# A sparse two-layer graph kernel: the order of a panel's stages on each engine

**Trace summary.** The page is one execution under the profiler, slowest core; times in us unless marked ns, Lnnn a source line. Parts: engine busy times, 40 slices in busy tenths (PEclk is TensorE's granted clock), DMA queues, the critical chain, the costliest instruction groups (busy, mean ns, idle before and its releaser), DMA issues.

```text
span 379.7 us, 7977 instructions
## 1 busy us (share of the span) xinstructions
PE 236.3 (62%) x2674; PEld 198.0 (52%) x2674; DVE 222.1 (58%) x964; ACT 116.1 (31%) x309; POOL 169.5 (45%) x180
## 2 busy tenths in 40 slices
PE   6996233167394855948558198780566977769630
PEld 2895132166393845938548095550354755547430
DVE  2232525547769798788988987647324665434330
ACT  3142131211213514435135344044312432433211
POOL 0000005738128275283753838200677777777600
PEclk9998555555576665766758589786689698988955
DMA  7999999999999999999931213000123133332201
GB/s 230 427 420 314 419 420 427 396 425 415 391 401 416 417 413 395 420 414 401 404 111 44 51 37 83 6 28 24 38 51 82 51 82 84 76 82 75 77 1 32
DMA packets 28387, 86.19 MB, mean 227 GB/s; under 512 B 4034, under 2 KB 16835, under 8 KB 20163
## 3 DMA queue, kind: packets, MB, share of 16 engines
q1 hardware_dynamic: 10418, 69.44, 44.8%
q0 software_dynamic: 4608, 9.74, 9.6%
q10 hardware_dynamic: 13330, 6.62, 6.2%
HBM read 79.37 MB, written 6.42 MB: 226 GB/s over the span
## 4 chain that ended last, share of the span: by engine, by line
DMA 29%; PE 19%; POOL 17%; DVE 14%; issue 13%; ACT 2%; ACTq 1%; DVEq 1%; SPq 1%; POOLq 0%
DMA s_ring<-adj_cols 18%; POOL s_gathered L350 17%; DMA s_gathered<-scaled_rows,s_idx 6%; PE s_ps_att L511 5%; DMA s_gathered<-table_rows,s_idx 4%; PE s_ps_att L572 2%; PE s_ps_att L432 2%; PE s_ps_words L442 1%; DMA s_w_sb<-w_t 1%; DVE s_top L785 1%; PE s_ps_edge L423 1%; PE s_ps_slot L453 1%; DVE s_spread L864 1%; PE s_ps_slot L423 1%; DVE s_stats L1021 1%
## 5 line engine op out<-in xcount | busy, mean ns | idle before, releaser
L350 POOL DMA_INDIRECT s_gathered<-table_rows,s_idx x72 | 70.4, 977 | 139.2 <-DMA table_rows<-s_table 59.2
L350 POOL DMA_INDIRECT s_gathered<-scaled_rows,s_idx x72 | 69.8, 969 | 49.4 <-DVE s_idx L1073 27.8
L395 PE MATMUL s_ps_words<-s_pack_w,s_ring 128*128 128x9 bf16 x1024 | 32.5, 168 | 34.1 <-DMA s_ring<-adj_cols 32.3
L395 PEld LDWEIGHTS s_ps_words<-s_pack_w,s_ring 128*128 128x128 bf16 x1024 | 29.6, 102 | 38.7 <-DMA s_ring<-adj_cols 33.9
L572 PE MATMUL s_ps_att<-s_select,s_gathered 128*128 128x256 f32 (+1 forms) x144 | 33.2, 383 | 20.0 <-DMA s_gathered<-scaled_rows,s_idx 20.0
L572 PEld LDWEIGHTS s_ps_att<-s_select,s_gathered 128*128 128x128 f32 x144 | 26.4, 211 | 28.7 <-DMA s_gathered<-scaled_rows,s_idx 25.6
L511 PE MATMUL s_ps_att<-s_gathered,s_select 128*128 128x132 f32 x240 | 39.1, 337 | 1.0 <-DVE s_gathered L972 1.0
L511 PEld LDWEIGHTS s_ps_att<-s_gathered,s_select 128*128 128x128 f32 x240 | 37.7, 247 | 2.0 <-DVE s_gathered L972 2.0
L453 PE MATMUL s_ps_slot<-s_by_slot,s_select 128*128 128x64 f32 x240 | 31.9, 298 | 2.3 <-DVE s_by_slot L907 2.3
L453 PEld LDWEIGHTS s_ps_slot<-s_by_slot,s_select 128*128 128x128 f32 x240 | 31.4, 215 | 2.5 <-issue 2.5
L317 POOL TENSOR_SCALAR s_select<-s_cst,s_edge_data 128x256 f32<-128x256 f32 (+1 forms) x32 | 29.2, 928 | 0.3
(11 more groups left out here) (149 smaller groups left out, 466.5 us busy)
## 6 DMA issues: line engine op xcount, KB each, us to landing
s_ring<-adj_cols SPq DMA_DIRECT2D x64, 1024.0 KB, 7.8
table_rows<-s_table ACTq DMA_DIRECT2D x4, 544.0 KB, 13.4
scaled_rows<-s_scaled ACTq DMA_DIRECT2D x8, 256.0 KB, 2.5
out<-s_result ACTq DMA_DIRECT2D x8, 256.0 KB, 2.4
s_gathered<-table_rows,s_idx POOLq DMA_INDIRECT x72
s_gathered<-scaled_rows,s_idx POOLq DMA_INDIRECT x72, 2.5
s_cst<-consts SPq DMA_DIRECT2D x1, 213.0 KB, 2.5
s_w_sb<-w ACTq DMA_DIRECT2D x1, 64.0 KB
```

The lines of the kernel that those rows point to most:

```text
L350: pool.indirect_dma_start(out=gathered[:, half, c, 0:width], out_offset=None, in_=source, in_offset=bass.IndirectOffsetOnAxis(ap=idx[:, ha ...
L395: ins = nc.tensor.matmul(ps_words[:, bank, place * GROUP:(place + 1) * GROUP], lhsT=values[:, b, j * P:(j + 1) * P, 1], rhs=pack_w[:], sta ...
```

**Timings so far.**

- median of 3 runs: 379.43 us (378.0 to 381.46)
- profiled execution: time / span: 381.54 us / 379.7 us
- granted TensorE clock, mean: 0.72
- VectorE busy: 222.1 us (58%)
- TensorE busy: 236.3 us (62%)
- GpSimd busy: 169.5 us (45%)
- ScalarE busy: 116.1 us (31%)

**Computes.**

```python
def layer0(H, A, W, a_l, a_r):            # 4 heads of 32
    Wh = (H @ W.T).reshape(n, 4, 32)
    e = score_l[:, :, None] + score_r.T[None, :, :]    # scores of Wh with a_l, a_r
    e = where(e >= 0, e, 0.2 * e)
    e = where((A + eye)[:, None, :] > 0, e, -inf)
    alpha = softmax(e, axis=2)
    return elu(einsum('nhm,mhd->nhd', alpha, Wh))

def layer1(X, A, W, b):
    A2 = A + 2 * eye
    dis = rsqrt(sum(A2, axis=1))
    return relu((A2 * dis[:, None] * dis[None, :]) @ X @ W.T + b)

x = layernorm(x + layer0(x, adj, ...))
x = layernorm(x + layer1(x, adj, ...))
```

**Modification.**

- The helper `pipeline` (peeled turns, a loop of two turns, drain turns) is gone; each engine has its turns written out by a Python loop, in both layers.
- Attention and moments of panel q-2 stand in turn q, behind `index` of q and `slot` of q-1; what needs the deviation (`centre`) is in the next turn, and ScalarE scales and stores panel q-3. The pipeline so has four stages.
- `weigh` and `place` are interleaved with `find`; the selections (`pick`) are a part of their own ahead of `index`, and `slot` is interleaved with `index`.
- On TensorE `hand_out` of q stands ahead of `add_up` of q-2, `slots` of q-1 behind it, and `pack` of panel q+1 is spread between them.
- On ScalarE the edge exponent (`edge_probs`) stays between the first distance and the others; the scaling and store are ahead of the distances, `keep` and the ELU exponent behind them, and `words` of q+1 near the end of the turn.
- The drain is written out, with warming matmuls in other places (14, 8 and 4).

```diff
-        def pipeline(eng, turn, stages):
-
-
-
-            peeled = 4 if stages > 1 else 2
-            for q in range(peeled):
-                turn(q, q % 2, [k for k in range(stages) if q - k >= 0])
-            with eng.Fori(peeled // 2, PANELS // 2) as u:
-                for half in range(2):
-                    turn(2 * u + half, half, list(range(stages)))
-            for q in range(PANELS, PANELS + stages - 1):
-                turn(q, q % 2, [k for k in range(stages) if q - k < PANELS])
...
+                pe.wait_ge(vec_find, FIND * q + FIND)
+                pe.wait_ge(vec_place, PLACE * q + PLACE)
...
-            def turn(q, half, now):
-                past = 1 - half
+            for k in range(LOADS):
+                pack(0, k)
+            for q in range(PANELS):
+                half, past = q % 2, (q + 1) % 2
 
                 def some(loads):
-                    if 0 in now:
+                    if q + 1 < PANELS:
                         for k in loads:
-                            pack(q, k)
-                last = isinstance(q, int) and q > PANELS
-                if 3 in now:
-                    if last:
-                        pe.wait_ge(words_summed, WBANKS * PANELS)
-                    slots(q - 3, past)
-                    if last:
-                        keep_warm(14)
-                some(range(0, 4))
-                if 1 in now:
-                    firsts(q - 1)
-                if 3 in now:
-                    shifts(q - 3, past)
-                    if last:
-                        keep_warm(4)
-                some(range(4, 6))
-                if 1 in now:
-                    hand_out(q - 1, past)
-                some(range(6, LOADS))
-                if 3 in now:
-                    add_up(q - 3, past)
-            pipeline(pe, turn, 4)
+                            pack(q + 1, k)
+                firsts(q)
+                some(range(0, 2))
+                if q >= 2:
+                    shifts(q - 2, half)
+                some(range(2, 4))
+                hand_out(q, half)
+                if q >= 2:
+                    add_up(q - 2, half)
+                some(range(4, 5))
+                if q >= 1:
+                    slots(q - 1, past)
+                some(range(5, LOADS))
+            pe.wait_ge(words_summed, WBANKS * PANELS)
+            shifts(PANELS - 2, 0)
+            add_up(PANELS - 2, 0)
+            keep_warm(14)
+            slots(PANELS - 1, 1)
+            keep_warm(8)
+            shifts(PANELS - 1, 1)
+            keep_warm(4)
+            add_up(PANELS - 1, 1)
...
-                if 0 in now:
-                    words(q)
-                if 4 in now:
-                    p = q - 4
-                    act.wait_ge(scaled_free[half], 8 * (p - half) + 16)
-                    act.wait_ge(mean_ready, p + 1)
-                    for j in range(TILES):
-                        nc.scalar.activation(scaled[:, half, j, :], att[:, half, j, :], ACT.Identity,
-                                             scale=rstd_dis[:, j:j + 1], bias=off_mean_dis[:, j:j + 1])\
-                            .then_inc(scaled_ready, 1)
-                    act.wait_ge(scaled_ready, TILES * p + TILES)
-                    act.dma_start(scaled_rows.rearrange("(b p) d -> p b d", p=P)[:, tiles(p), :],
-                                  scaled[:, half, :, :]).then_inc(scaled_free[half], 16)
-                    for j in range(TILES):
-                        nc.scalar.activation(hidden[:, one(TILES * p + j), :], att[:, half, j:j + 1, :], ACT.Identity,
-                                             scale=rstd[:, j:j + 1], bias=off_mean[:, j:j + 1])\
-                            .then_inc(hidden_ready, 1)
-                if 3 in now:
-                    p = q - 3
-                    act.wait_ge(att_ready, p + 1)
-                    nc.scalar.activation(att_exp[:], att[:, past, :, :], ACT.Exp).then_inc(att_exp_done, 1)
-                    act.wait_ge(moments_ready, TILES * p + TILES)
-                    nc.scalar.activation(log_var[:], moments[:, :, 1], ACT.Ln, bias=eps[:, 0:1]).then_inc(act_stat, 1)
-                    act.wait_ge(act_stat, p + 1)
-                    nc.scalar.activation(rstd[:], log_var[:], ACT.Exp, scale=-0.5).then_inc(rstd_done, 1)
-                if 2 in now:
-                    act.wait_ge(self_ready, q - 1)
-                    nc.scalar.activation(self_prob[:, half, :, :], row_max[:, half, :, :], ACT.Exp)\
-                        .then_inc(self_exp, 1)
-                if 0 in now:
-                    distances(q, [0])
-                if 2 in now:
-                    act.wait_ge(score_ready, q - 1)
-                    nc.scalar.activation(edge_p[:], edge_s[:, 2, :, :], ACT.Exp).then_inc(score_exp, 1)
-                if 0 in now:
-                    distances(q, range(1, TILES))
-                    root_degree(q)
-                if 0 in now:
-                    act.wait_ge(edges_spread, q + 1)
-                    wait(act, share_ready, SHARE * (q - 1))
-                    nc.scalar.activation(edge_data[:, half, :, :], edge_out, ACT.Copy).then_inc(edges_saved, 1)
...
                 act.sem_inc(scaled_free[half], 16)
-            pipeline(act, turn, 5)
+            words(0)
+            for q in range(PANELS):
+                half, past = q % 2, (q + 1) % 2
+                if q >= 3:
+                    send(q - 3, past)
+                if q >= 2:
+                    self_edge(q - 2, half)
+                distances(q, [0])
+                if q >= 2:
+                    edge_probs(q - 2)
+                distances(q, range(1, TILES))
+                if q >= 3:
+                    keep(q - 3, past)
+                edges(q, half)
+                root_degree(q)
+                if q >= 2:
+                    elu_exp(q - 2, half)
+                if q + 1 < PANELS:
+                    words(q + 1)
+                if q >= 2:
+                    deviation(q - 2)
+            send(PANELS - 3, 1)
+            keep(PANELS - 3, 1)
+            for p in range(PANELS - 2, PANELS):
+                half = p % 2
+                self_edge(p, half)
+                edge_probs(p)
+                elu_exp(p, half)
+                deviation(p)
+                send(p, half)
+                keep(p, half)
...
+            def pick(q, half):
+
+                wait(dve, att_summed, q - 1)
+                for c in range(SHARE, CHUNKS):
+                    choose(nc.vector, half, c, edge_data[:, half, c, ROW:ROW + 1], select_ready)
+                    yield
+
             def slot(q, half):
 
                 mark, settle, link, taken = counter(dve, vec_slot, SLOT, q)
                 data = edge_data[:, half, :, :]
-                for c in range(SHARE, CHUNKS):
-                    choose(nc.vector, half, c, data[:, c, ROW:ROW + 1], select_ready)
...
+                assert taken() == NORM - 2, ("NORM", taken())
+
+            def centre(q):
+
+                mark, settle, link, taken = counter(dve, vec_norm, NORM, q)
+                dve.wait_ge(moments_ready, TILES * q + TILES)
                 dve.wait_ge(rstd_done, q + 1)
                 mark(nc.vector.scalar_tensor_tensor(out=off_mean[:], in0=moments[:, :, 0], scalar=-1.0, in1=rstd[:],
                                                     op0=ALU.mult, op1=ALU.mult),
                      nc.vector.tensor_tensor(rstd_dis[:], rstd[:], dis[:, tiles(q)], ALU.mult))
                 yield
-                settle()
+                dve.wait_ge(vec_norm, NORM * q + NORM)
                 nc.vector.tensor_tensor(off_mean_dis[:], off_mean[:], dis[:, tiles(q)], ALU.mult)\
                     .then_inc(mean_ready, 1)
-                assert taken() == NORM, ("NORM", taken())
-
-            def turn(q, half, now):
-                past = 1 - half
-                alternate(*([find(q, half)] if 0 in now else []),
-                          *([later(1, in_turn(attend(q - 3, past), later(1, moment(q - 3, past))))]
-                            if 3 in now else []),
-                          *([later(6, greatest(q - 2, half))] if 2 in now else []))
-                alternate(*([place(q, half)] if 0 in now else []),
-                          *([weigh(q - 2, half)] if 2 in now else []))
-                alternate(*([slot(q - 1, past)] if 1 in now else []))
-                alternate(*([index(q, half)] if 0 in now else []))
-            pipeline(dve, turn, 4)
+
+            for q in range(PANELS):
+                half, past = q % 2, (q + 1) % 2
+                alternate(find(q, half),
+                          *([later(1, centre(q - 3))] if q >= 3 else []),
+                          *([in_turn(greatest(q - 2, half), weigh(q - 2, half))] if q >= 2 else []),
+                          later(6, place(q, half)))
+                alternate(*([pick(q - 1, past)] if q >= 1 else []))
+                alternate(index(q, half), *([later(1, slot(q - 1, past))] if q >= 1 else []))
```

(68 more changed lines are left out.)

**Predicted.** The start of the last gather and the work behind it were taken to set the end. Terms +10 - 4 + 7 - 2.5 = +10.5 us, loops perhaps giving back 1 or 2, led to 388 us, range 376 to 396.

**Outcome.** The edit cost 2.8% of the run time.

| | before | changed |
|---|---|---|
| median | 380.44 us (378.0 to 381.46, 4 runs) | 391.13 us (390.23 to 391.48, 4 runs) |
| ratio, 95% interval | | 1.0284 [1.0241, 1.0327] |
| profiled execution: time / span | 381.54 / 379.7 us | 390.82 / 389.1 us |
| VectorE busy | 222.1 us | 216.9 us |
| mean granted clock | 0.72 | 0.707 |

The account below looks back on a forecast made before the run.

Parts of the forecast that it names:

- The last `find` 8 to 12 us later: VectorE's full turns from panel 2: attention and moments standing alone lengthen a turn from 22.4 to about 25 us, delaying `find`.
- Some 4 us given back before the last gather: Between last `find` and last gather: placing ahead of time and the hand-out ahead of the sums recover some 4 us.
- Some 7 us under the last gather: In the drain: about 21 us of VectorE's work and sums ahead of panel 7's `slot`, 7 more than the 14 us gather.
- 2.5 us saved behind `slot`: After the last gather: fewer warming matmuls and a `greatest` on its own save about 2.5 us.
- 1 or 2 us from the unrolled loops: In the second part, which keeps its order: unrolled loops may give back 1 or 2 us.
- The strongest way to the other side: VectorE's turn fits the stream's 21.5 us, the last gather starts some 8 us earlier: 375 us; faster overall given 0.19.

**Why the prediction was right, and which of its terms were not.**

The main cause of the measured loss (391.13 against 380.44 us, ratio 1.0284 [1.0241, 1.0327]) is the order of the drain on VectorE. `slot` of the last panel, which needs only the last gather, was put behind attention and moments of the panel before, which need that panel's sums. It started at 248.62 us instead of 239.27, while the last gather had started at 225.45 and 225.20. With `slot` alone moved ahead of that attention the changed kernel took 384.96 us; with the whole old drain under the new turns 381.09 us, 0.999 [0.9944, 1.0036] of the kernel before; and the old kernel with only this order put in took 387.72 us against 380.86, a ratio of 1.0134 [1.0066, 1.0201]. So this order by itself makes half to two thirds of the loss; the rest lies in the other parts of the new drain.

The forecast was 388 us in a range of 376 to 396, slower as the likely side. Its frame held: the start of the last gather and the work behind it set the end. Its terms, one by one:

- **The last `find` 8 to 12 us later, because a full turn grows from 22.4 to 25 us: mis-sized.** It started 6.4 us later (207.10 against 200.70). The changed turns took 24.2 us in the mean of the last four (110.47 to 207.10). The 22.4 us of before was the last turn alone; the mean of its last four was 23.6 us (106.19 to 200.70), so the turn grew by 0.5 us and not by 2.6. Of the 6.4 us, 4.3 were there at the `find` of panel 3 already, by which time the changed kernel has done one attention more. In the changed kernel each of these `find` also waits 0.6 to 0.8 us for its words, whose last matmuls stand behind the slots on TensorE; in the kernel before three of the last four wait for nothing.
- **Some 4 us given back before the last gather: mis-sized and put down to the wrong thing.** From the last `find` to the last gather it took 18.35 us instead of 24.5, so 6.15 us came back. VectorE is busy for 6.4 us less in this stretch (15.5 against 21.9 us) and idle for about as long. What it no longer does there is one attention with its moments, 5 to 6 us, which now stands ahead of `find` and not inside it: the work was moved over the mark from which both terms are counted. The two terms therefore cancel but for what the turns cost otherwise, and they did, to 0.25 us. The forecast named two other reasons. The interleaving of `place` with `find` has no part in it: with `place` put back behind `find` the stretch was 18.2 us and the kernel took 390.21 us. The hand-out ahead of the sums is nothing new: it stood ahead of them in the kernel before as well (218.44 and 219.66 us, now 218.32 and 219.52).
- **Some 7 us under the last gather: right in mechanism, wrong by an adding error.** The forecast lists attention 5, greatest and weigh 6, sums 6 and attention with deviation 6 ahead of `slot`. These add up to 23, and it says about 21. Measured are 4.8, 6.5, 5.1 and 6.8 us, together 23.2 (225.45 to 248.62). Put right, the term is 9 and not 7, and against the kernel before `slot` was 9.35 us late. Part of it is not the order: the sums of panel 6 took 5.10 us instead of 3.64, since 14 and 4 warming matmuls no longer stood ahead of them, and ScalarE's scaling and hidden rows of panel 5 held up an exponent by 0.8 us.
- **2.5 us saved behind `slot`: failed.** From `slot` to the second layer it took 28.03 us against 28.09. The shorter warming did let the shifts go 2 us sooner after the slots, but the slots themselves took 6.24 us instead of 4.53.
- **1 or 2 us from the unrolled loops: not seen.** From the start of the second layer to the end of the span it took 112.5 us, before 112.3.

So the mechanism of the drain was right, but that the sum came so near (10.5 in the forecast, 9.4 between the two spans) was luck: the turns were charged 6 us net where they cost none, and the drain 4.5 where it cost 9. The strongest way to the other side, in which the last gather starts 8 us earlier and the time is 375 us, did not come about: it started no earlier at all. It needed VectorE to fit its turn into the stream's time for a panel, which the forecast put at 21.5 us. By the 56 loads issued from 33.8 to 186.7 us it was 22.2 us, and VectorE's turns took 24.2.

The chain of waits of the changed kernel reads just so. In it stand the sums of panel 6, its attention, and only then `slot`; no gather is on this stretch:

```profile
236.72 5.10 PE s_ps_att L500 x30
...
242.11 0.75 DVE s_att L1014 x2
...
246.29 0.79 DVE s_stats L1038 x4
...
248.70 0.68 DVE s_by_slot L924
249.38 0.14 issue
249.52 6.24 PE s_ps_slot L440 x30
```

The section "Engine vs sequencer instructions" of the page "PSUM — Partial Sum Buffer" of the Trainium skill says that the queues of ScalarE, VectorE and GpSimd are strictly first in, first out. The trace agrees: `slot` started only behind the last of panel 6's instructions that stood ahead of it (248.62). By estimate that is some 9 us after its rows had landed, if they took the 14.1 us from the first gather instruction that they took in the kernel before.

What no run tests apart is the rest of the step from the last gather to the second layer, 45.0 us with `slot` moved alone against 42.2 before. The traces show where it stands. With `slot` moved alone, the last slots begin 19.2 us after the last gather instead of 15.0, behind the sums of panel 6 and the 14 warming matmuls, and are then done in 3.46 us instead of 4.53. With the warming ahead of the sums and ScalarE's order restored as well, they begin at 15.3 us, but the step stays at 44.8: the last sums take 5.42 us instead of 3.64, and an exponent that they need comes 0.5 us later. The rest came back (42.9 us) only when attention of panels 5 and 6 was interleaved with `greatest`, 14 warming matmuls stood behind the slots, and ScalarE had its old order for panel 7, all together.

**What to carry to other kernels.**

Where a pipeline is filled and drained, order the drain for itself: on an in-order engine put first what waits for the last transfer and feeds the longest chain behind it, and let work of the earlier panel fill the time in which its result is awaited. Where an engine has work for nearly all of a turn, as VectorE here, moving a stage from one side of a mark to the other changes the times at the mark by equal and opposite amounts; count such a move once, at the point where the drain begins. Take a turn's period from the mean of several turns and not from the last one.

**What the runs showed of the hardware.**

An idle TensorE added to the price of a late operand: the last `slot` was 9.35 us late, and the 30 matmuls behind it took 1.7 us longer. The same 30 matmuls took 3.46 us straight behind 14 warming matmuls, 4.53 us in the kernel before (granted clock 0.76, behind 2.3 us idle), 6.24 us in the changed kernel (granted clock 0.54, behind 4.69 us idle), and 6.63 us behind 8.83 us idle, in the old kernel with the new order. The 30 matmuls of the sums took 3.64 us at a granted clock of 1.00 and 5.10 us at 0.70. With the same 12 warming matmuls in the stretch ahead of them, the last sums took 3.64 us in the changed kernel, where TensorE had been idle for 0.31 us of it, and 5.27 and 5.42 us in two of the kernels with `slot` moved, where it had been idle for 1.8 and 1.9 us. The stretches of TensorE's clock, kernel before and changed kernel, with busy us and instructions of PE, PEld, DVE, ACT and POOL, then the granted clock, DMA share and GB/s:

```profile
252.10:255.80 3.70, 3.64 (x30) 3.45 (x30) 1.55 (x4) 2.37 (x6) 0.00 (x0) 1.00 0.24 71
240.10:244.70 4.60, 4.53 (x31) 4.50 (x32) 3.67 (x12) 0.63 (x1) 0.00 (x0) 0.76 0.01 4
```

```profile
236.70:241.80 5.10, 5.08 (x31) 5.01 (x32) 2.82 (x5) 0.00 (x0) 4.02 (x4) 0.70 0.08 14
249.50:255.80 6.30, 6.28 (x31) 6.20 (x32) 0.32 (x3) 2.59 (x7) 0.00 (x0) 0.54 0.15 44
```

Part 1 of the page "TensorE: Matmul & The Clock Gate" of the Trainium skill says that the gate which follows TensorE's activity knows only half and full rate. By that, a value between 0.5 and 1 is a stretch with both levels, 1.2 and 2.4 GHz, in it; the trace agrees as far as stretches of 0.50 (245.4 to 248.9 us in the kernel before) and of 1.00 are found in it, and the slots of the changed kernel, at 0.54, ran almost wholly at the lower level. In this case warming matmuls helped the slots where they ended as the wait ended. The 14 of the changed kernel ended at 244.8 us, the slots began at 249.52, and their 6.24 us are near the 6.63 us that they took where TensorE had been idle for 8.83 us.
